# Second attention: weighted sums and what follows them one step later, the projection two; two of the gated layer's roots on GpSimd; the bias in the residual

## The chip, the cores and the metric

One core of a Trainium2 chip runs the whole kernel. The metric is the device time of one execution in microseconds. TensorE does the matmuls, VectorE and ScalarE read their results in PSUM, GpSimd works in SBUF alone, and SyncE issues the DMAs.

## The reference

Images are cut into patches, projected to 256 features and joined with text rows; then four layers follow, each with a residual. `S` = 164 rows per sample, 16 samples, 16 heads of 16.

```python
h = concatenate([tokens(x), txt], axis=1)
h = h + attention0(layernorm(h))          # q and k normalised per head
h = h + gated(layernorm(h))               # down(silu(gate(x)) * up(x)), 768 hidden
h = h + attention1(layernorm(h))          # the second attention, below
h = h + plain(layernorm(h))               # gelu, binarised weights, 1024 hidden

def attention1(x):
    xn = layernorm(x) * ln_gamma + ln_beta
    Q, K, V = heads(xn @ Wq.T), heads(xn @ Wk.T), heads(xn @ Wv.T)
    p = softmax(clip(Q @ K.T * 0.125, -10, 10))
    return x + 0.1 * (merge(p @ V) @ Wo.T + bo)
```

## The kernel before

The features lie on the partitions, and the 2624 rows are cut into eight tiles of `T` = 328 columns (two samples). Each layer goes over the eight tiles. Every engine has its program written out by hand, in the order in which it runs, and semaphores join them; an engine that waits holds everything behind it in its own program.

An attention goes over eight steps `i` of `NS` = 32 slots `g`, one tile per step, and each engine has a function for one slot: `pe_step`, `act_step`, `dve_step`; GpSimd and SyncE have one for a whole step (`pool_tile2`, `sp_tile`). In the second attention a slot is one block of scores: TensorE writes it to one of four banks (`scores`), VectorE clips it into SBUF (`clip`), which frees the bank. After four blocks, at g = 3, 7, 11, ..., ScalarE takes one exponential over the four (`exponentials`, ahead of all else in its slot). TensorE uses it in two halves (`weighted`), which `weighted_at` places by `LAG`: the sums of block t stand at g = 4t + 4 + LAG and two slots later. Everything that follows is placed by `LAG` as well: after two blocks ScalarE copies the far halves of the sums (`far_halves`), VectorE adds the halves and takes a reciprocal (`normalise`: L1120, L1123), shuffles and multiplies (`divide`: L1129, L1133), ScalarE rounds to 16 bits (`high_out`), GpSimd takes the rest (`low_out`, L1167). A step has four such groups n = 0 to 3; the late ones fall into the next step. Once all four of a tile are there, in the step after it, TensorE projects them (`project`, two halves k), ScalarE scales and adds the bias (`update1`), VectorE adds the residual (`update`), and the layer norm of the next layer begins (`norm_mean`, `dve_center`, `act_square`, `norm_var`; its root on GpSimd; `norm_back`). Between them stand the projections of the tile after next (`qk`, `copy_qk`, `high_qk`, `low_qk`, then a round trip through DRAM that SyncE issues) and the values of the next.

`claim` guards a bank of PSUM: whoever takes it waits until the one before has been read. Banks 0 and 1 are shared by `qk`, the values, the projection and the norms.

The gated layer's norm is normalised twice (`ln_z` for the residual, then once more for the attention). Its reciprocal roots are three Newton steps on VectorE in PSUM bank 0 (`root_first`, `steps`, `root_last`: L136, L138, L141, the spread over the rows L150). The norms of its last two tiles, 6 and 7 (`LAST - 1` and `LAST`), are worked in step 0 of the second attention, while the scores already run:

```python
def norm_var(self, pe, l):
    claim(pe, 0, self.ln.s["ln_root"], self.ln.NR * (l + 1))
    self.ln.pe_var(pe, l)
```

After the attention's last slot the plain layer begins, in slots (i, m), with the rest of the attention's last tile placed among its first: the remaining sums, `normalise` and `divide` n = 3, `high_out`, `dve_scale` of tile 6, and the projection of tile 7.

## Time and profile before

| | before |
|---|---|
| median of 3 runs | 901.87 us (901.24 to 905.17) |
| profiled execution | 899.96 us |
| its span, first to last instruction | 898.2 us |
| mean granted TensorE clock | 0.905 |
| busy: TensorE, VectorE, ScalarE, GpSimd | 747.3, 643.6, 516.8, 378.9 us |

The span is what the trace covers; the execution's own time is 1.8 us longer. Busy times are of the whole span, and the stages differ. The second attention's first clip is at 529.57 us of the span and its last ends at 787.79; the gated layer's norms end in between, and the plain layer fills the rest.

### The profile page before, as it was taken

How to read it: one execution, taken by the hardware profiler on the slowest of the kernel's cores; microseconds unless marked ns; L12 is line 12 of the kernel's file. 1: busy time of each engine (PE TensorE's matmuls, PEld its weight loads, DVE VectorE, ACT ScalarE, POOL GpSimd, SP SyncE). 2: the span in 40 equal slices, each digit the busy share in tenths (PEclk: the TensorE clock that was granted, in tenths of full speed). 3: DMA queues.
4: the chain of work that ended last, by engine and by line, in shares of the span. 5: the costliest groups of instructions: out<-in, count | busy, mean ns of one | idle time of the engine just before them, and what ended most of it. 6: DMA issues, size and time to landing. Idle time of an engine off the chain costs nothing.

```text
span 898.2 us, 17965 instructions
## 1 busy us (share of the span) xinstructions
PE 747.3 (83%) x6360; PEld 432.8 (48%) x6360; DVE 643.6 (72%) x1537; ACT 516.8 (58%) x1096; POOL 378.9 (42%) x612
## 2 busy tenths in 40 slices
PE   1966899889898988888889967787988988878996
PEld 1744645445554545335556743433434443345664
DVE  8875686767768686563776587789888788856443
ACT  2466565747476565454455654676777666554554
POOL 7413144546364641234454552223442433163654
PEclk9968979998999988589999996999889797798999
DMA  9004433223030321000000472325524540000111
GB/s 262 8 1 83 72 109 72 64 61 78 1 77 13 67 59 19 2 1 1 1 1 1 78 110 88 76 39 84 76 52 55 91 75 3 1 1 16 31 31 46
DMA packets 64857, 45.12 MB, mean 50 GB/s; under 512 B 9600, under 2 KB 63456, under 8 KB 64768
## 3 DMA queue, kind: packets, MB, share of 16 engines
q1 hardware_dynamic: 64768, 43.97, 24.7%
q8 instruction: 51, 0.84, 0.4%
q14 instruction: 38, 0.31, 0.1%
HBM read 30.34 MB, written 13.43 MB: 49 GB/s over the span
## 4 chain that ended last, share of the span: by engine, by line
PE 34%; issue 19%; DVE 19%; POOL 8%; ACT 6%; DMA 4%; SPq 3%; POOLq 0%; DVEq 0%; ACTq 0%
PE bank L932 5%; PE bank L1440 4%; POOL r L1742 4%; DVE pr L1112 4%; PE bank L915 4%; PE bank L885 4%; SPq L1195 3%; PE bank L953 3%; PE bank L831 3%; DVE rden L1123 2%; PE bank L249 2%; DMA ks<-bounce 2%; PE bank L865 2%; PE bank L1455 2%; DVE nd L1120 2%
## 5 line engine op out<-in xcount | busy, mean ns | idle before, releaser
L915 PE MATMUL bank<-qs,ks 114*128 114x328 f16 (+1 forms) x512 | 156.6, 336 | 23.9 <-DVE pr L1112 10.9
L932 PE MATMUL bank<-pr,vp 82*32 82x164 f32 x2048 | 138.5, 347 | 12.4 <-ACT pr L1011 11.9
L1008 ACT ACTIVATE pr<-bank 82x328 f32<-82x328 f32 x256 | 107.0, 437 | 70.6 <-PE bank L915 68.0
L1086 DVE TENSOR_REDUCE mx<-bank 82x3 f32<-82x492 f32 (+1 forms) x192 | 112.2, 600 | 49.1 <-PE bank L865 48.1
L1112 DVE TENSOR_SCALAR pr<-bank 82x328 f32<-82x328 f32 x256 | 113.2, 482 | 24.1 <-PE bank L915 23.9
L1167 POOL TENSOR_TENSOR ol<-on,oh 128x164 f16<-128x164 f32 x64 | 32.1, 501 | 220.4 <-ACT oh L1045 220.4
L1011 ACT ACTIVATE pr<-pr 82x1312 f32<-82x1312 f32 x64 | 82.9, 1295 | 37.0 <-DVE pr L1112 36.8
L915 PEld LDWEIGHTS bank<-qs,ks 114*128 114x128 f16 (+1 forms) x512 | 48.4, 102 | 80.1 <-DVE pr L1112 25.7
L865 PE MATMUL bank<-ks,qs 112*128 112x164 f16 x512 | 74.1, 253 | 13.6 <-DVE mx L1086 9.2
L932 PEld LDWEIGHTS bank<-pr,vp 82*32 82x32 f32 x2048 | 42.8, 114 | 87.3 <-issue 55.9
L1123 DVE RECIPROCAL rden<-nd 128x164 f32<-128x164 f32 x64 | 75.4, 1178 | 2.2
L1742 POOL TENSOR_TENSOR r<-r 128x328 f16<-128x328 f32 x64 | 52.0, 813 | 42.0 <-DVE r L1716 39.9
L1161 POOL TENSOR_TENSOR qkl<-qc,qkh 128x328 f16<-128x328 f32 x64 | 51.9, 824 | 39.1 <-ACT qkh L999 39.1
L1694 ACT ACTIVATE r<-bank,b_sb,alpha 128x328 f32<-128x328 f32 x64 | 39.9, 624 | 47.1 <-PE bank L1646 41.2
L865 PEld LDWEIGHTS bank<-ks,qs 112*128 112x128 f16 x512 | 41.9, 104 | 51.2 <-DVE mx L1086 29.5
L1568 POOL TENSOR_TENSOR r<-r 128x328 f16<-128x328 f32 x48 | 38.8, 809 | 64.2 <-ACT r L1503 63.7
L1716 DVE CAST r<-r 128x328 f16<-128x328 f32 x64 | 24.1, 376 | 48.6 <-ACT r L1694 48.0
L831 PE MATMUL bank<-xh,wqkv 128*128 128x328 f16 x256 | 51.2, 326 | 8.5 <-ACT qc L989 2.9
L1661 PE MATMUL bank<-r,late 128*128 128x328 f16 x256 | 48.1, 308 | 9.1 <-DVE r L1724 5.5
L1496 ACT ACTIVATE r<-bank 128x328 f32<-128x328 f32 x48 | 21.3, 444 | 53.8 <-PE bank L1440 53.8
L300 POOL TENSOR_TENSOR xl<-ln_xn,xh 128x656 f16<-128x656 f32 x24 | 34.6, 1440 | 36.1 <-ACT xh L296 36.1
L1525 DVE SCALAR_TENSOR_TENSOR r<-bank,r 128x328 f32<-128x328 f32 x48 | 23.9, 498 | 32.7 <-ACT r L1496 32.2
(228 smaller groups left out, 1617.7 us busy)
## 6 DMA issues: line engine op xcount, KB each, us to landing
qs<-bounce SPq DMA_DIRECT2D x112, 82.0 KB, 3.2
ks<-bounce SPq DMA_DIRECT2D x112, 82.0 KB, 3.9
bounce<-qkh SPq DMA_DIRECT2D x32, 164.0 KB, 2.4
bounce<-qkl SPq DMA_DIRECT2D x32, 164.0 KB, 2.8
out<-r SPq DMA_DIRECT2D x8, 320.0 KB
r<-in_txt SPq DMA_DIRECT2D x4, 512.0 KB, 9.9
r<-in_L_ffn_w SPq DMA_DIRECT2D x2, 1024.0 KB, 7.9
xs<-in_x SPq DMA_DIRECT2D x3, 576.0 KB, 7.4
```

The source lines that it names most:

```text
L831: m = pe.matmul(bank[b][:, 0:T], wqkv[wi][:, c, k * P:(k + 1) * P], xi[:, c, tile_cols(a)], start=(n == 0), stop=(n == 5))
L865: m = pe.matmul(self.maxb[u % 2][:, x * S:(x + 1) * S], qs_flat[par][hh][0:self.KR, q0:q0 + P], ks[par][0:self.KR, p0 + x, bb * S:(bb + 1) ...
L915: pe.matmul(self.score_bank(i, g)[:, 0:T].rearrange("p (h q) -> p h q", h=2), ks_flat[par][0:self.KX, k0:k0 + P], qs_pair[par][0:self.KX, ...
L932: m = pe.matmul(self.avb[c][32 * jj:32 * jj + 32, hh * S:(hh + 1) * S], vp[par][:, bb, kt, c * JJ + jj, hh, :], pr[:, t % PR, jj, hh * S:( ...
L1008: act.activation(pr[:, t % PR, jj, :], self.score_bank(i, g)[0:SH, 0:T], ACT.Exp, scale=DH ** -0.5).then_inc(s["ex"], 1)
L1011: act.activation(pr[:, t % PR, :, :], pr[:, t % PR, :, :], ACT.Exp).then_inc(s["ex"], 1)
L1086: v.tensor_reduce(mx[:, bb, qt, 8 * hh + p0:8 * hh + p0 + n], self.maxb[u % 2][0:SH, 0:n * S].rearrange("p (h k) -> p h k", h=n), AX.X, AL ...
L1112: v.tensor_scalar(pr[:, t % PR, jj, :], self.expb[g % self.ER][0:SH, 0:T], -10.0, 10.0, ALU.max, ALU.min).then_inc(s["cl"], 1)
L1123: v.reciprocal(rden[:, c, :], nd[:, c, 1, :]).then_inc(s["rd"], 1)
L1161: p.tensor_tensor(qkl[:, k, :], qc[:, k, :], qkh[:, k, :], ALU.subtract).then_inc(s["qlo"], 1)
L1661: mm = pe.matmul(bank[6 + k][:, 0:T], wt[:, KD * self.M + m * KD + k, :], x[:, m % self.HR, :], start=(m == 0 and n == 0), stop=(m == self ...
L1742: p.tensor_tensor(p_hl[:, m % self.HR, :], p_hid[:, m % 2, :], p_hh[:, m % self.HR, :], ALU.subtract).then_inc(s["hl"], 1)
```

## The change

- `LAG` of the second attention is 4 instead of 3: the weighted sums and what is placed by it come one slot later. The third `normalise` and `divide` of a step fall to slots 0 and 1 of the next, and those of the last tile into the plain layer's first slot.
- The projection moves by two slots (12, 13 to 14, 15), the update with it, and the mean from 15 to 17.
- The update multiplies by 0.1 and adds the residual in one instruction from PSUM; `update1` goes. The bias is added to the residual earlier (`bias`): for tiles 0 to 4 in the gated layer, for 5 to 7 in steps 1 to 3.
- The roots of the gated layer's tiles 6 and 7 are taken on GpSimd in SBUF (`pool_steps`); bank 0 is free once the variance has been read. Their other parts are placed anew in step 0.
- The four projections of tile 2 in step 0 stand at g = 18, 20, 22, 24 instead of all at 20.

```diff
                 root_guess(v, self.w["ve"][:, w], self.w["rstd"][:, w], self.s["ln_root"])
+            def pool_steps(self, p, n, half):
+                s, both = self.s, lambda buf: buf[:, :].rearrange("p (f j) -> p f j", f=2)
+                x, r, t = both(self.w["ve"]), both(self.w["rstd"]), both(self.w["t"])
+                for k in range(3):
+                    done = self.NR * n + 1 + 3 * k
+                    p.wait_ge(s["ln_root"], done)
+                    p.tensor_tensor(t, x, r, ALU.mult).then_inc(s["ln_root"], 1)
+                    p.wait_ge(s["ln_root"], done + 1)
+                    p.tensor_tensor(t, t, r, ALU.mult).then_inc(s["ln_root"], 1)
+                    p.wait_ge(s["ln_root"], done + 2)
+                    p.tensor_tensor(t, t, three_halves[:, :].unsqueeze(1).to_broadcast([P, 2, SH]), ALU.add).then_inc(half, 1)
+                    p.wait_ge(half, 3 * (n + 2 - NT) + k + 1)
+                    p.tensor_tensor(r, r, t, ALU.mult).then_inc(s["ln_root"], 1)
+                for f in range(2):
+                    self.wide(p, n, f)
...
                 self.KX = self.KR + 2 if self.first else self.KR
-                self.LAG = 2 if self.first else 3
+                self.LAG = 2 if self.first else 4
+                self.PROJ = 12 if self.first else 14
                 self.maxb = bank[2:4]
...
                 own = (("qsq", "qvar", "qve", "qroot", "qbc", "qn", "qa", "mm", "mx", "ml", "mt", "mtc", "mrow") if self.first
-                       else ("w_in", "cl", "up", "bo", "prep", "zero", "wt", "wcp"))
+                       else ("w_in", "cl", "bias", "bo", "prep", "zero", "wt", "wcp"))
                 self.s = semaphores("qk", "qc", "qhi", "qlo", "qout", "kout", "stk", "v", "vp", "sc", "ex", "av",
...
-            def update1(self, act, l, k):
-                s = self.s
-                act.wait_ge(s["pj"], 2 * l + k + 1)
-                if l:
-                    act.wait_ge(s["h"], 2 * l)
-                act.activation(upd[:, k, :], bank[1 - k][:, 0:T], ACT.Identity, scale=0.1, bias=bo01[:, k:k + 1]).then_inc(s["up"], 1)
+            def bias(self, act, l):
+                act.wait_ge(self.before.s["ln_res"], l + 1)
+                if l == 0:
+                    act.wait_ge(self.s["bo"], 1)
+                for k in range(KD):
+                    act.activation(hT[:, k, tile_cols(l)], hT[:, k, tile_cols(l)], ACT.Identity, bias=bo01[:, k:k + 1]).then_inc(self.s["bias"], 1)
...
                 else:
-                    v.wait_ge(s["up"], 2 * l + k + 1)
-                    v.tensor_tensor(hT[:, k, tile_cols(l)], hT[:, k, tile_cols(l)], upd[:, k, :], ALU.add).then_inc(s["h"], 1)
+                    v.wait_ge(s["bias"], 2 * l + 2)
+                    v.wait_ge(s["pj"], 2 * l + k + 1)
+                    v.scalar_tensor_tensor(out=hT[:, k, tile_cols(l)], in0=bank[1 - k][:, 0:T], scalar=0.1, in1=hT[:, k, tile_cols(l)],
+                                           op0=ALU.mult, op1=ALU.add).then_inc(s["h"], 1)
...
                 if i == 0:
-                    return dict(QK=(20, 20, 20, 20), HIGH=(24, 25, 26, 27), VAL=26)
+                    return dict(QK=(18, 20, 22, 24), HIGH=(20, 22, 24, 26), VAL=26)
                 return dict(QK=(1, 10, 18, 25), HIGH=(4, 13, 21, 28), VAL=6)
...
                     self.norm_back(pe, i - 2)
-                if i and g in (12, 13):
-                    self.project(pe, l, g - 12)
+                if i and g in (self.PROJ, self.PROJ + 1):
+                    self.project(pe, l, g - self.PROJ)
                 if self.first and has_a and g == 11:
...
                     self.ln.act_hi(act, i - 2)
-                if not self.first and i and g in (12, 13):
-                    self.update1(act, l, g - 12)
+                if not self.first and i in (1, 2, 3) and g == 13:
+                    self.bias(act, i + 4)
                 if has_a and g in w["HIGH"]:
...
                     self.copy_maxima(v, i, 1)
+                if i and not self.first and g < 2:
+                    (self.normalise, self.divide)[g](v, l, 2)
                 if i and g == 4 + self.LAG:
...
                     self.divide(v, l, 3)
-                if i and g in (13, 14):
-                    self.update(v, l, g - 13)
+                if i and g in (self.PROJ + 1, self.PROJ + 2):
+                    self.update(v, l, g - self.PROJ - 1)
                 if g in (12 + self.LAG, 20 + self.LAG, 28 + self.LAG):
                     self.normalise(v, i, (g - 12 - self.LAG) // 8)
-                    if g == 31:
-                        self.divide(v, i, (g - 12 - self.LAG) // 8)
                 if g in (13 + self.LAG, 21 + self.LAG, 29 + self.LAG) and g < NS:
...
                 self.att = att
-                self.s = semaphores("w_in", "cast", "turn", "wt", "up", "act", "hid", "hh", "hl", "dn", "h")
+                self.s = semaphores("w_in", "cast", "turn", "wt", "up", "act", "hid", "hh", "hl", "dn", "h", "half")
                 work = lnw | {"ve": bank[0][:, SH:3 * SH], "last": bank[0][:, SH:3 * SH], "t": bank[0][:, 3 * SH:5 * SH]}
                 self.ln = Norm(bank[0], True, twice=True, work=work, back=bank[1], before=att.ln, xc=[lnw["xc"], xc2])
+                self.tail = Norm(bank[0], True, twice=True, s=self.ln.s, back=bank[1], before=att.ln, xc=[lnw["xc"], xc2])
...
             def norm_var(self, pe, l):
-                claim(pe, 0, self.ln.s["ln_root"], self.ln.NR * (l + 1))
+                if l < NT - 2:
+                    claim(pe, 0, self.ln.s["ln_root"], self.ln.NR * (l + 1))
+                else:
+                    claim(pe, 0, self.ln.s["ln_ve"], l + 1)
                 self.ln.pe_var(pe, l)
...
                 self.ln.steps(v, l, range(0, 1))
+            def root_tail(self, v, l):
+                self.tail.dve_ve(v, l)
+                self.tail.dve_guess(v, l)
...
         att0.MEAN, att0.SPREAD = 16, 26
-        att1.MEAN, att1.SPREAD = 15, 27
+        att1.MEAN, att1.SPREAD = 17, 27
...
                         score_free = (ffn0.s["hid"], K0 * NT - 1 + g // 2) if i == 0 and g < 4 else None
-                        sum_free = (ffn0.s["h"], 2 * NT) if i == 0 and g == 7 else None
+                        sum_free = (ffn0.s["h"], 2 * NT) if i == 0 and g == 8 else None
                         att1.pe_step(pe, i, g, score_free, sum_free)
...
                             att0.ln.act_square(act, LAST)
+                        if i >= 3 and m == 3:
+                            att1.bias(act, i - 3)
                         if (i, m) == (2, 1):
...
                                 ffn0.affine_hi(act, LAST - 2)
-                            if g == 6:
+                            if g == 8:
                                 ffn0.ln.act_square(act, LAST)
-                            if g == 11:
+                            if g == 15:
                                 ffn0.affine_hi(act, LAST - 1)
-                            if g == 19:
+                            if g == 31:
                                 ffn0.affine_hi(act, LAST)
...
                             if g == 1:
-                                ffn0.root_first(v, LAST - 1)
-                            if g == 2:
-                                ffn0.ln.steps(v, LAST - 1, range(1, 2))
-                            if g == 3:
-                                ffn0.root_last(v, LAST - 1)
-                            if g == 5:
+                                ffn0.root_tail(v, LAST - 1)
+                            if g == 7:
                                 ffn0.ln.dve_center(v, LAST)
-                            if g == 8:
+                            if g == 12:
                                 ffn0.ln.dve_scale(v, LAST - 1)
-                            if g == 10:
+                            if g == 14:
                                 ffn0.ln.dve_scale2(v, LAST - 1)
-                            if g == 11:
-                                ffn0.root_first(v, LAST)
-                            if g == 12:
-                                ffn0.ln.steps(v, LAST, range(1, 2))
-                            if g == 13:
-                                ffn0.root_last(v, LAST)
-                            if g == 16:
+                            if g == 15:
+                                ffn0.root_tail(v, LAST)
+                            if g == 25:
                                 ffn0.ln.dve_scale(v, LAST)
-                            if g == 18:
+                            if g == 30:
                                 ffn0.ln.dve_scale2(v, LAST)
...
                         if (i, m) == (0, 0):
-                            att1.normalise(v, LAST, 3)
-                            att1.divide(v, LAST, 3)
+                            for n in (2, 3):
+                                att1.normalise(v, LAST, n)
+                                att1.divide(v, LAST, n)
                             att1.ln.dve_scale(v, LAST - 1)
...
                     else:
-                        for l in (LAST - 2, LAST - 1):
-                            ffn0.ln.pool_residual(p, l)
-                            ffn0.ln.pool_lo(p, l)
+                        ffn0.ln.pool_residual(p, LAST - 2)
+                        ffn0.tail.pool_steps(p, LAST - 1, ffn0.s["half"])
+                        ffn0.ln.pool_lo(p, LAST - 2)
+                        ffn0.ln.pool_residual(p, LAST - 1)
+                        ffn0.tail.pool_steps(p, LAST, ffn0.s["half"])
+                        ffn0.ln.pool_lo(p, LAST - 1)
                         att1.low_out(p, 0, 0)
+                        att1.low_qk(p, 2, range(4))
+                        att1.low_out(p, 0, 1)
                         ffn0.ln.pool_residual(p, LAST)
                         ffn0.ln.pool_lo(p, LAST)
-                        att1.low_out(p, 0, 1)
-                        att1.low_qk(p, 2, range(4))
```

## Rows read from the trace of the kernel before

**Rows 1.** Stretches: us; busy us (count) of PE, PEld, DVE, ACT, POOL; clock, DMA.
```profile
529.57:577.18 47.61, 32.00 (x263) 15.60 (x263) 34.96 (x90) 24.91 (x40) 13.72 (x13) 0.82 0.40 86
577.18:787.79 210.61, 177.57 (x1634) 86.77 (x1634) 182.31 (x419) 139.30 (x245) 71.11 (x136) 0.88 0.34 56
761.88:787.79 25.91, 21.50 (x190) 8.36 (x182) 23.45 (x57) 14.84 (x23) 6.16 (x12) 0.75 0.01 2
```
**Rows 2.** VectorE's groups in steps 1 to 7 (577.18 to 787.79).
```profile
L1112 DVE TENSOR_SCALAR pr<-bank 82x328 f32<-82x328 f32 x224 | 98.6, 482 | 17.5 <-PE bank L915 17.3
L1123 DVE RECIPROCAL rden<-nd 128x164 f32<-128x164 f32 x27 | 31.8, 1178 | 0.9
L1120 DVE SCALAR_TENSOR_TENSOR nd<-bank,half_lo,far 128x328 f32<-128x328 f32 x28 | 15.5, 552 | 7.5 <-ACT far L1030 7.5
L1144 DVE TENSOR_TENSOR hT<-hT,ln_z 128x328 f32<-128x328 f32 x14 | 9.5, 677 | 0.0
L1133 DVE TENSOR_TENSOR on<-nd,rown 128x164 f32<-128x164 f32 x28 | 9.3, 332 | 1.0
L1129 DVE STREAM_SHUFFLE rown<-rden 128x164 f32<-128x164 f32 x27 | 8.9, 330 | 0.0
```
**Rows 3.** The chain that ended last, 778 to 782: start us, us, what.
```profile
778.67 1.23 DVE pr L1112 x3
779.90 0.02 issue
779.93 1.31 ACT pr L1011
```
**Rows 4.** The timeline just behind it: start us, us, instruction [idle before <-releaser].
```profile
781.13 0.66 ACT L1030 ACTIVATE far<-bank,half_hi 128x164 f32<-128x164 f32 x2
781.82 0.56 DVE L1120 SCALAR_TENSOR_TENSOR nd<-bank,half_lo,far 128x328 f32<-128x328 f32 x1 [0.31 <-ACT far L1030]
```
**Rows 5.** Waits in steps 1 to 7: us in total, times, longest.
```profile
PEld bank L932 <- ACT pr L1011: 17.5, 23, 1.7
```
**Rows 6.** The timeline of step 0.
```profile
538.38 2.52 PE L185 MATMUL bank<-hT,ones_d 128*128 128x328 f32 x4 [5.45 <-DVE ln_wide L150]
563.21 0.73 PE L831 MATMUL bank<-xh,wqkv 128*128 128x328 f16 x4 [1.88 <-ACT qc L989]
565.95 0.49 DVE L1112 TENSOR_SCALAR pr<-bank 82x328 f32<-82x328 f32 x1 [6.11 <-PE bank L915]
```
**Rows 7.** Groups with shapes apart: L136 in step 0, the others over the span.
```profile
L136 DVE TENSOR_TENSOR bank<-bank,ln_rstd 128x164 f32<-128x164 f32 x6 | 2.0, 327 | 0.1
L150 DVE TENSOR_TENSOR ln_wide<-spread_in,bank 128x328 f32<-128x328 f32 x16 | 7.2, 493 | 0.3
L1140 DVE SCALAR_TENSOR_TENSOR hT<-bank,hT 128x328 f32<-128x328 f32 x16 | 7.8, 486 | 1.2 <-PE bank L953 1.2
L1167 POOL TENSOR_TENSOR ol<-on,oh 128x164 f16<-128x164 f32 x64 | 32.1, 501 | 220.4 <-ACT oh L1045 220.4
L150 POOL TENSOR_TENSOR ln_wide<-spread_in,ln_rstd 128x328 f32<-128x328 f32 x14 | 11.5, 822 | 1.1
```
**Rows 8.** The timeline where the plain layer begins.
```profile
794.33 0.89 DVE L264 TENSOR_TENSOR ln_xn<-ln_xc,bank 128x328 f32<-128x328 f32 x2
799.80 0.73 PE L1661 MATMUL bank<-r,late 128*128 128x328 f16 x4 [1.57 <-POOL r L1742]
```
**Rows 9.** The timeline near the last clips, 786 to 788.
```profile
786.08 1.71 DVE L1112 TENSOR_SCALAR pr<-bank 82x328 f32<-82x328 f32 x4
786.25 0.36 POOL L136 TENSOR_TENSOR ln_t<-ln_ve,ln_rstd 128x82 f32<-128x82 f32 x1 [0.73 <-DVE ln_rstd L128]
786.68 0.36 POOL L138 TENSOR_TENSOR ln_t<-ln_t,ln_rstd 128x82 f32<-128x82 f32 x1
```
**Rows 10.** ScalarE's groups: the gated layer's first activation; `update1`.
```profile
L1496 ACT ACTIVATE r<-bank 128x328 f32<-128x328 f32 x48 | 21.3, 444 | 53.8 <-PE bank L1440 53.8
...
L1037 ACT ACTIVATE ln_z<-bank,bo 128x328 f32<-128x328 f32 x14 | 7.5, 534 | 5.8 <-PE bank L953 5.6
```

More of the change, by code:

```diff
@@ L948, in project @@
                 pe.wait_ge(s["olo"], 4 * l + 4)
-                claim(pe, 1 - k, s["h" if self.first else "up"], 2 * l + k + 1)
+                claim(pe, 1 - k, s["h"], 2 * l + k + 1)
                 n = 0
@@ L1836, in _ @@
                                 ffn0.norm_var(pe, LAST - 1)
-                            if g == 5:
+                            if g == 7:
                                 ffn0.norm_mean(pe, LAST)
-                            if g == 8:
+                            if g == 12:
                                 ffn0.norm_back(pe, LAST - 1)
-                            if g == 10:
+                            if g == 13:
+                                ffn0.norm_var(pe, LAST)
+                            if g == 14:
                                 ffn0.norm_back2(pe, LAST - 1)
-                            if g == 11:
-                                ffn0.norm_var(pe, LAST)
-                            if g == 16:
+                            if g == 25:
                                 ffn0.norm_back(pe, LAST)
-                            if g == 18:
+                            if g == 30:
                                 ffn0.norm_back2(pe, LAST)
@@ L1850, in _ @@
                             ffn1.pe_turn(pe, 2 * (i - 3) + g // 29)
-                att1.weighted_at(pe, LAST, NS + 1)
+                for n in range(2):
+                    att1.weighted_at(pe, LAST, NS + 2 * n)
                 for i in range(NT):
@@ L1856, in _ @@
                         if i == 0 and m == 0:
-                            att1.weighted_at(pe, LAST, NS + 3)
-                            att1.weighted_at(pe, LAST, NS + 5)
+                            att1.weighted_at(pe, LAST, NS + 4)
+                            att1.weighted_at(pe, LAST, NS + 6)
                             att1.norm_back(pe, LAST - 1)
@@ L1963, in _ @@
                             att1.high_out(act, LAST, 3)
-                        if i == 0 and m in (6, 7):
-                            att1.update1(act, LAST, m - 6)
                         if (i, m) == (1, 2):
@@ L2034, in _ @@
                             if g == 1:
[L2035 to L2040 removed]
+                                ffn0.root_tail(v, LAST - 1)
+                            if g == 7:
                                 ffn0.ln.dve_center(v, LAST)
[L2042 removed]
+                            if g == 12:
                                 ffn0.ln.dve_scale(v, LAST - 1)
[L2044 removed]
+                            if g == 14:
                                 ffn0.ln.dve_scale2(v, LAST - 1)
[L2046 to L2052 removed]
+                            if g == 15:
+                                ffn0.root_tail(v, LAST)
+                            if g == 25:
                                 ffn0.ln.dve_scale(v, LAST)
[L2054 removed]
+                            if g == 30:
                                 ffn0.ln.dve_scale2(v, LAST)
```

10 lines of the change are left out of this document (removed).

## The prediction

> **What bounds the kernel now.** I read the waits first, then busy time by step of the second attention, its VectorE groups, and at last the chain of waits inside single steps. The kernel has no one bound: each stage has its own. Seven steps of the second attention take 210.61 us, 30 us each, and the step before them, which still finishes the gated layer, takes 47.61 us [rows 1]. In the seven, VectorE is busy for 182.31 us (87%), TensorE for 177.57, ScalarE for 139.30 and GpSimd for 71.11 [rows 1]. VectorE's 28.3 idle us are 17.3 of waiting for scores, 7.5 of waiting for `far` ahead of `normalise`, and 3.5 of small gaps [rows 2]. So whatever makes VectorE wait longer in these steps is paid there unless it takes the place of those 28.3 us. TensorE meanwhile waits 17.5 us for exponentials [rows 5], and this is what a later weighted sum can take away.
>
> One loop matters most. VectorE clips four scores at 0.43 us each [rows 9], ScalarE takes one exponential of the four, TensorE uses it. The reader is to see in [rows 3] that the exponential starts 0.03 us after its last clip and runs 1.31 us, and in [rows 4] what happens where `far` stands right behind an exponential in ScalarE's queue: the exponential starts at 779.93, `far` at 781.13, and `normalise` on VectorE only at 781.82. From the end of the clip to `normalise` that is 1.92 us.
>
> **The change part by part.** *The second attention's lag, 3 to 4.* Exponentials stand on ScalarE at g = 3, 7, 11, ... of a step, ahead of everything else at that g. With lag 3 `far_halves` stood at g = 6, 14, 22, 30, between them. With lag 4 it stands at 7, 15, 23, 31: behind an exponential each time, one that needs the clip of the same g. `normalise` follows at g = 0, 8, 16, 24 on VectorE with one clip between (0.43). So each `normalise` now has a forced wait of 1.92 - 0.43 = 1.5 us; the one at g = 16 has also the two updates in front (0.49 each [rows 7], L1140 is the same form) and waits 0.5. That is 3 x 1.5 + 0.5 = 5.0 us per step, 35 us over seven steps, where 7.5 was waited before. Queued behind the waiting `normalise` on VectorE are the next clips, behind those the scores (TensorE's ring has four banks), the exponential and the sums. `high_out` moves to g = 3, 11, 19, 27 and stands behind an exponential too; behind it come GpSimd's `low_out` and the projection, which moves by two, from 12 to 14, so it meets them about where it did.
>
> VectorE's own work in the seven steps: fourteen updates fall from 0.677 [rows 2] to 0.49, -2.7 us. Step 7 takes over one `normalise` and `divide` (0.55 + 1.18 + 0.33 + 0.33 = 2.4 [rows 2]), because each step now starts with the third one of the step before it and step 0 has two, not three: +2.4. So VectorE needs 182.0 busy + 35 forced + 3.5 small gaps = 220.5 us even if every wait for scores goes: +9.9. If all 17.3 us of them stay it is +27.2. TensorE loses its 17.5 us of waiting and gets ahead while VectorE stands, so most must go; I keep a quarter: **+14.2** (bounds +9.9 and +27.2 if the wait is on the path).
>
> *The bias* leaves ScalarE's `update1` (0.53 us twice a step [rows 10], off VectorE's path) for the gated stage, where tiles 0 to 4 take two Identity activations each. ScalarE waits there 1.1 us per slot for TensorE (53.8 over 48 [rows 10]), which hides them; uncovered, ten at 0.53 would be 5.3 us. In steps 1 to 3 the other six stand before an exponential: **+0.3**, bounds 0 and 5.3.
>
> *The roots on GpSimd.* In step 0 VectorE loses 18 root instructions of 0.33 and four spreads of 0.49 [rows 7]: 7.9 us, and the third `normalise` with its `divide`, 2.4. Busy 34.96 [rows 1] becomes 24.7. On GpSimd a root is twelve instructions of 0.50 (L1167 has the size 128x164) with 0.07 between two of them (786.25 + 0.36 to 786.68 [rows 9]), then a spread of 0.82 [rows 7]: 7.7 us from the guess to the broadcast, twice. GpSimd has the time, and the low halves of tiles 5 and 6 that queue behind it aren't used before steps 3 and 4. `norm_var` of the two tiles now frees bank 0 once the variance is read, so TensorE's 5.45 us ahead of the mean [rows 6] go. The four `qk` at g = 20, for which VectorE stood 6.11 us while TensorE waited for ScalarE's copies [rows 6], are spread over 18 to 24; three share bank 1 and still wait for a copy. The roots move no DMA; the earlier low halves of tile 2 let its round trip start earlier on SP, and step 2 is a step away.
>
> What VectorE will still wait in step 0, walked in order of g: 1.5 at the start for the gated layer's last sums; 2.5 at g = 12 for GpSimd's first root (it needs 7.7, VectorE is there after eleven clips, an update and a centering less what stood before the guess, some 5 to 6); 3.0 forced ahead of two `normalise`; 2.2 for the copies between the `qk`; 2.8 for the other broadcasts and the values that queue for bank 1. That is 12.0, so 36.7 us in place of 47.61: **-10.9**. The floor is TensorE's 32.00 busy [rows 1], -15.6; if all the 12.65 old idle stays beside 3.0 new, it is -7.2.
>
> A rule speaks against this part. One root instruction takes 0.50 on GpSimd against 0.33 on VectorE, 1.5 times as long [rows 7]. The Trainium skill, "GPSIMD Engine Reference", section "Engine selection", keeps elementwise work on VectorE, since GpSimd is about 2 times slower with two inputs. By its factor twelve instructions would take an estimated 12 x 0.16 = 1.9 us more and, waited for at g = 12, the sum would be 1.9 higher; the rows decide.
>
> *The end of the stage.* The third `normalise` and `divide` of the last tile now come behind the last layer's first `high`, ahead of the fourth. Before, the fourth started right after it and the normalised tile was scaled at 794.33 [rows 8]. Now 2.4 us of VectorE, a `high_out` (0.33) and the two `far` (0.66 [rows 4]) come in between; ScalarE's next GELU and VectorE's next `high` queue behind, and TensorE, which already waits for GpSimd at 799.80 [rows 8], gets them later: **+3.3**, less the little that TensorE can make up; bounds 0 and 3.4.
>
> **Sum.** -10.9 + 14.2 + 0.3 + 3.3 = +6.9 on the profiled execution's 899.96 us: 906.9. That execution lies 1.9 below the median of 901.87, so I forecast 901.87 + 6.9 = **908.8**.
>
> **The rivals.** *The lag does what it is for.* If VectorE isn't what ends the steps where `normalise` waits, the forced waits fall into time that TensorE needs anyway, and half of the waits for scores go as well: the seven steps change by -2.7 + 2.4 - 8.6 = -8.9, and the sum is -10.9 - 8.9 + 0.3 + 3.3 = -16.2: 885.7. The waits of 17.5 us [rows 5] speak for it, and the values, `qk` and projections on TensorE between g = 6 and 15, behind which one of the four waits can hide. The 87% and, above all, step 7 speak against it: it has neither `qk` nor values, and VectorE is busy for 23.45 of its 25.91 us [rows 1]. It decides from the point where the seven steps grow by less than 10.9 - 3.6 = 7.3 us together. *Only the least is paid:* all waits for scores go, +9.9, and step 0 reaches -13: +0.5, 902.4, no change. *The worst:* the forced waits come on top of the old ones, +27.2, and step 0 gains 7.2: +23.6, 925.5.
>
> *GpSimd's roots hold VectorE up.* If each of their 17.0 us (24 x 0.57 and four spreads) stopped VectorE, step 0 would lose its gain: 908.8 + 17.0 = 925.8. Against it, four clips took 1.71 us, the usual 0.43 each, while GpSimd ran root steps [rows 9]. The Trainium skill, "Perfetto Trace Analysis", section "Optimizing Scalar/DVE Operations", warns that moving work between the two might not help since they share an SBUF read port; these clips read PSUM, and the trace shows no such loss on them.
>
> **How the numbers follow.** Half a per cent, 4.5 us, is about what a measurement here can tell from no change. Forecast (904 to 917): 0.50, of which a tenth of all lies inside 906.4; least paid, or near it: 0.19; the lag works: 0.18; the worst: 0.10; GpSimd holds VectorE: 0.03. So faster 0.18, same 0.29, slower 0.53. The range leaves out the outer half of the lag's case and most of the last two: 894 to 919; the forecast's own is 904 to 917.
>
> **What would show it.** Right: in steps 1 to 7 VectorE's wait for `far` ahead of `normalise` rises from 7.5 us to near 35 and its wait for scores falls below 10; step 7 takes about 31 us; no step of the second attention but step 0 is shorter; TensorE's wait for exponentials nearly goes. Step 0 takes 34 to 40 us, with no root instruction on VectorE. The scaling ahead of the last layer moves about 3 us later behind the last clip. It is wrong if `far` is found ahead of the exponential in time, if `normalise` waits while clips are not due, or if step 0 keeps more than 40 us.

## The result and the profile after

The changed kernel takes 937.03 us (median of four runs, 930.3 to 940.52); the kernel before, run beside it, 901.96. The ratio is 1.037, 95% interval 1.031 to 1.044: slower, in the direction of the forecast and by far more than its 908.8, outside its range (894 to 919). The profiled execution took 930.3 us, 30.3 more than that of before. It is the fastest of the four, so the trace below accounts for 30.3 of the 35.1 us between the medians. All ratios leave out executions in the chip's slower state, which are two of the ten of the first experiment below and no others.

The stretches of the changed kernel, step 0, steps 1 to 7 and step 7, with the columns of [rows 1]:

```profile
526.07:566.92 40.85, 32.01 (x243) 15.73 (x244) 26.07 (x64) 20.26 (x33) 27.92 (x40) 0.79 0.46 98
566.92:813.49 246.57, 193.94 (x1652) 92.63 (x1654) 181.36 (x423) 137.18 (x242) 70.00 (x133) 0.84 0.31 48
780.01:813.49 33.48, 26.41 (x201) 9.38 (x201) 25.11 (x61) 14.83 (x23) 8.66 (x19) 0.65 0.01 1
```

The second attention begins 3.5 us earlier than before, step 0 is 6.8 us shorter, steps 1 to 7 are 36.0 longer, and what follows takes 115.0 in place of 110.4, 4.6 more: -3.5 - 6.8 + 36.0 + 4.6 = +30.3. The first term is not the change's to explain: the kernels below start this stage between 527 and 537 us, one of them at 533.0 with nothing changed ahead of it. The one part of the change that lies ahead, the bias, is taken up further down.

VectorE's groups in steps 1 to 7, for [rows 2]: clip, `normalise`, `update`.

```profile
L1130 DVE TENSOR_SCALAR pr<-bank 82x328 f32<-82x328 f32 x225 | 98.6, 480 | 23.1 <-PE bank L932 22.7
L1138 DVE SCALAR_TENSOR_TENSOR nd<-bank,half_lo,far 128x328 f32<-128x328 f32 x28 | 15.6, 558 | 39.9 <-ACT far L1047 39.9
L1163 DVE SCALAR_TENSOR_TENSOR hT<-bank,hT 128x328 f32<-128x328 f32 x14 | 6.8, 484 | 0.0
```

VectorE is busy for 181.36 us, where 182.0 was forecast, and idle for 65.2: 39.9 for `far` (35 forecast), 22.7 for scores (4.3 forecast, 17.3 before). The waits of the same stretch (total, times, longest) name what else is new (PEld is TensorE's loading of weights):

```profile
PEld bank L949 <- ACT pr L1028: 11.2, 19, 0.8
PE bank L970 <- POOL ol L1187: 9.6, 7, 1.8
```

TensorE waits less for exponentials, 11.2 in place of 17.5 [rows 5], and this is what later sums do. The last line is one that was hardly there (0.5 us before): the projection (L970) waits for `low_out` once in each of the seven steps.

The chain of waits in one step shows the loop of [rows 3] with the new pieces in it: exponential, `far`, `normalise`, reciprocal, and only then the next clip.

```profile
711.15 1.28 ACT pr L1028
712.43 0.57 ACT far L1047 x2
713.01 0.03 issue
713.03 0.57 DVE nd L1138
713.60 0.02 issue
713.63 1.18 DVE rden L1141
```

The timeline shows why the same wait, 1.5 where ScalarE is free, is up to 3.3 ahead of `normalise` at g = 24:

```profile
699.96 2.52 DVE L1130 TENSOR_SCALAR pr<-bank 82x328 f32<-82x328 f32 x6
700.49 1.30 ACT L1028 ACTIVATE pr<-pr 82x1312 f32<-82x1312 f32 x1 [1.48 <-DVE pr L1130]
701.69 0.32 ACT L1063 ACTIVATE oh<-on 128x164 f16<-128x164 f32 x1
...
701.92 0.73 ACT L204 ACTIVATE ln_sq<-ln_xc 128x656 f32<-128x656 f32 x1
...
702.56 0.46 ACT L1016 ACTIVATE qkh<-qc 128x328 f16<-128x328 f32 x1
702.92 0.57 ACT L1657 ACTIVATE late<-bank 128x512 f16<-128x512 f32 x1
...
703.40 1.28 ACT L1028 ACTIVATE pr<-pr 82x1312 f32<-82x1312 f32 x1
...
704.59 0.66 ACT L1047 ACTIVATE far<-bank,half_hi 128x164 f32<-128x164 f32 x2
...
705.28 0.56 DVE L1138 SCALAR_TENSOR_TENSOR nd<-bank,half_lo,far 128x328 f32<-128x328 f32 x1 [2.80 <-ACT far L1047]
```

The six clips are those of g = 19 to 24 and end at 702.48, the one of g = 23 some 0.43 earlier. Its exponential could start there and starts at 703.40, because `high_out`, the square, `high_qk` and a turned weight's copy stand in front of it. The square follows the mean, so it too came behind the exponential of g = 19 with the change. `far` and `normalise` inherit the 1.35 us.

And the projection, in the timeline of the step that follows:

```profile
725.06 1.30 ACT L1028 ACTIVATE pr<-pr 82x1312 f32<-82x1312 f32 x1 [0.83 <-DVE pr L1130]
...
726.26 0.32 ACT L1063 ACTIVATE oh<-on 128x164 f16<-128x164 f32 x1
726.66 0.49 POOL L1187 TENSOR_TENSOR ol<-on,oh 128x164 f16<-128x164 f32 x1 [7.17 <-ACT oh L1063]
727.21 0.73 PE L970 MATMUL bank<-oh,wpro 128*128 128x328 f16 x4 [1.42 <-POOL ol L1187]
...
728.40 0.50 DVE L1130 TENSOR_SCALAR pr<-bank 82x328 f32<-82x328 f32 x1 [1.34 <-PE bank L932]
```

`high_out` stands behind the exponential of g = 11, `low_out` behind `high_out`, the projection behind `low_out`, and behind the projection on TensorE the score of g = 15, for which VectorE stands 1.34 us. TensorE cannot have written that score earlier: its program has the projection in front. Added up by slot, 13.1 of the 22.7 us that VectorE waits for scores lie ahead of the clips of g = 15 (11.3) and 16 (1.8), whose scores come right behind the two halves of the projection.

### The profile page after: what moved, and what is told of

It is laid out like the page before. It is cut to its first block, busy times and chain, and to the rows that moved or that the text cites. A ratio compares the mean times of both kernels' runs of the same rounds, so it can differ in the third digit from the quotient of the medians.

```text
span 928.5 us, 17973 instructions
## 1 busy us (share of the span) xinstructions
PE 758.3 (82%) x6360; PEld 435.8 (47%) x6360; DVE 634.9 (68%) x1515; ACT 513.7 (55%) x1096; POOL 393.0 (42%) x640
## 4 chain that ended last, share of the span: by engine, by line
PE 28%; DVE 21%; issue 19%; ACT 10%; POOL 9%; DMA 4%; SPq 3%; POOLq 0%; ACTq 0%; DVEq 0%
DVE rden L1141 5%; PE bank L1461 4%; POOL r L1770 4%; DVE pr L1130 4%; PE bank L902 3%; SPq L1215 3%; ACT pr L1028 3%; PE bank L970 3%; PE bank L949 2%; PE bank L848 2%; DVE nd L1138 2%; DMA ks<-bounce 2%; PE bank L932 2%; ACT far L1047 2%; PE bank L1476 2%
## 5 line engine op out<-in xcount | busy, mean ns | idle before, releaser
L932 PE MATMUL bank<-qs,ks 114*128 114x328 f16 (+1 forms) x512 | 162.2, 336 | 43.3 <-DVE pr L1130 29.2
L882 PE MATMUL bank<-ks,qs 112*128 112x164 f16 x512 | 70.8, 244 | 18.1 <-DVE mx L1104 11.2
L1138 DVE SCALAR_TENSOR_TENSOR nd<-bank,half_lo,far 128x328 f32<-128x328 f32 x64 | 35.4, 554 | 48.3 <-ACT far L1047 48.3
L1722 ACT ACTIVATE r<-bank,b_sb,alpha 128x328 f32<-128x328 f32 x64 | 39.9, 623 | 46.8 <-PE bank L1674 41.2
L1596 POOL TENSOR_TENSOR r<-r 128x328 f16<-128x328 f32 x48 | 38.8, 809 | 63.1 <-ACT r L1527 62.6
L882 PEld LDWEIGHTS bank<-ks,qs 112*128 112x128 f16 x512 | 39.8, 101 | 53.7 <-DVE mx L1104 31.0
L848 PE MATMUL bank<-xh,wqkv 128*128 128x328 f16 x256 | 51.8, 330 | 10.6 <-ACT late L1657 3.5
L902 PE MATMUL bank<-wqkv,xh 128*82 128x256 f16 x256 | 46.8, 314 | 3.3 <-DVE ln_z L281 2.4
```

Of the source, the lines that this page charges most:

```text
L848: m = pe.matmul(bank[b][:, 0:T], wqkv[wi][:, c, k * P:(k + 1) * P], xi[:, c, tile_cols(a)], start=(n == 0), stop=(n == 5))
L882: m = pe.matmul(self.maxb[u % 2][:, x * S:(x + 1) * S], qs_flat[par][hh][0:self.KR, q0:q0 + P], ks[par][0:self.KR, p0 + x, bb * S:(bb + 1) ...
L902: m = pe.matmul(bank[to][0:SH, kt * D:(kt + 1) * D], xi[:, c, bass.ds(b * T + bb * S + kt * SH, SH)], wqkv[wi][:, c, 2 * D:3 * D], start=( ...
L932: pe.matmul(self.score_bank(i, g)[:, 0:T].rearrange("p (h q) -> p h q", h=2), ks_flat[par][0:self.KX, k0:k0 + P], qs_pair[par][0:self.KX, ...
L1138: v.scalar_tensor_tensor(out=nd[:, c, :, :], in0=self.avb[c][:, 0:2 * S].rearrange("p (y q) -> p y q", y=2), scalar=half_lo[:, 0:1], in1=f ...
```

## The experiments

Two suspects are the places of `far_halves` and of `high_out` behind the exponential in ScalarE's slots (the order theory); the rivals are the later sums themselves, the later `normalise` and `divide` on VectorE, and the new roots and bias. The number of each run is its median, then its ratio to the kernel before in the same set of runs (900.7, 902.05, 899.06 and 900.78 us); the ratio and its 95% interval are taken over all the executions and not from the two medians. "Steps 1 to 7" and the waits are those of its one profiled execution; two kernels below with the same program in step 0 differ there by 1.1 us (35.76 and 36.86), so less than that is not read as a difference.

**`far_halves` ahead of the exponential**, in the changed kernel:

```diff
+                if i and g == 3 + self.LAG:
+                    self.far_halves(act, l, 3)
+                if g in (11 + self.LAG, 19 + self.LAG, 27 + self.LAG):
+                    self.far_halves(act, i, (g - 11 - self.LAG) // 8)
                 self.exponentials(act, i, g)
-                if i and g == 3 + self.LAG:
-                    self.far_halves(act, l, 3)
-                if g in (11 + self.LAG, 19 + self.LAG, 27 + self.LAG):
-                    self.far_halves(act, i, (g - 11 - self.LAG) // 8)
```

> The changed kernel with one order turned round: in a slot of the second attention ScalarE runs far_halves ahead of the exponential instead of behind it. If the order in the slot is the cause, VectorE's wait for far ahead of normalise in steps 1 to 7 falls from 39.9 us to under 12, the seven steps shorten from 246.6 us to 215 to 225, and the kernel takes 905 to 915 us; the projection's wait for GpSimd's low halves (9.6 us on TensorE) stays. If it is the sums' later slot itself, or the roots on GpSimd, nothing of this changes and it stays at 930 to 940 us.

898.47 us, 0.996 (0.992 to 1.000): faster than the order theory had it, though the wait for `far` fell a little less. Steps 1 to 7 take 216.86 us, 29.7 less than in the changed kernel, 26.9 of it from that wait; the waits for scores and for the projection mostly stay. `act_step` serves both attentions, so this edit and the next two turn the order round in the first attention too; the second starts at 527.20, 529.72 and 532.33 us in them, no earlier than in the changed kernel, so what they gain is not from there.

```profile
DVE pr L1130 <- PE bank L932: 20.9, 23, 2.4
...
DVE nd L1138 <- ACT far L1047: 13.0, 12, 2.1
PE bank L970 <- POOL ol L1187: 6.9, 7, 1.5
```

**`far_halves` and `high_out` ahead of it:** the lines above, and those of `high_out` with them.

> As e1_far_first, and high_out too ahead of the exponential of its slot. If the order is the cause, the projection's wait for low_out falls from 9.6 us to under 4 as well, and the kernel takes 895 to 907 us, 5 to 10 under e1_far_first. If the order isn't, 930 to 940 us.

891.87 us, 0.989 (0.985 to 0.993), again below what was expected. Steps 1 to 7: 207.84. The projection's wait is gone from the list, and VectorE's wait for scores falls to 13.8:

```profile
DVE pr L1130 <- PE bank L932: 13.8, 22, 1.8
...
DVE nd L1138 <- ACT far L1047: 10.4, 11, 1.9
```

**`high_out` alone ahead of it,** `far_halves` left behind:

> The changed kernel with high_out alone set ahead of the exponential in ScalarE's slot; far_halves stays behind it. If the exponential in front of high_out holds up low_out, the projection and so the scores behind it on TensorE, TensorE's wait for low_out goes from the list, VectorE's wait for scores falls from 22.7 us to 12 to 15, the wait for far stays at 35 to 42, and steps 1 to 7 take 232 to 238 us: 917 to 928 in all. If the waits for scores follow from VectorE standing for far, they stay above 20 and the time stays at 930 to 940.

921.73 us, 1.020 (1.014 to 1.026). Steps 1 to 7: 231.66, 14.9 less than in the changed kernel. The wait for `far` is all there and the wait for scores falls below what it was before the change:

```profile
DVE nd L1138 <- ACT far L1047: 41.4, 28, 3.1
...
DVE pr L1130 <- PE bank L932: 7.0, 11, 1.2
```

So the waits for scores did not follow from VectorE standing for `far`. Ahead of g = 15 and 16 they are 0.6 us in place of 13.1. Of the 36.0 us in steps 1 to 7, the place of `high_out` carries 14.9 and the other 21.1 are left with `far` in its late place; both together, undone above, give 38.7. The two don't add: with `far` already ahead, `high_out` was worth 9.0.

**One of the two in the kernel before:** `far_halves` one slot later there, behind the exponential of g = 7, 15, 23, 31, everything else untouched.

```diff
-                if i and g == 3 + self.LAG:
+                late = self.LAG + (0 if self.first else 1)
+                if i and g == 3 + late:
                     self.far_halves(act, l, 3)
-                if g in (11 + self.LAG, 19 + self.LAG, 27 + self.LAG):
-                    self.far_halves(act, i, (g - 11 - self.LAG) // 8)
+                if g in (11 + late, 19 + late, 27 + late):
+                    self.far_halves(act, i, (g - 11 - late) // 8)
```

> The kernel before with one thing changed: the second attention's far_halves one slot later on ScalarE, behind the exponential of g = 7, 15, 23, 31, with normalise left where it was on VectorE. The order theory: each normalise now stands 1.92 us less what TensorE needed anyway, four times a step, so the wait for far ahead of normalise rises from 7.5 us to between 40 and 54, steps 1 to 7 take 240 to 260, and the time is 930 to 950. The theory that the later sums cost the time: far moves alone, the sums stay, and it stays within 5 us of 901.

952.85 us, 1.054 (1.046 to 1.062), 2.9 above the range and the cost at full price: here no clip lies between, four waits of 1.92 in seven steps are 53.8 us, and 23 of the 27 waits on record are 1.93 to 1.96.

```profile
DVE nd L1120 <- ACT far L1030: 53.7, 27, 2.9
...
DVE pr L1112 <- PE bank L915: 12.9, 21, 1.8
```

Steps 1 to 7 don't rise by all 46 of these: they take 253.07, 42.5 more than before, as the waits for scores give 4.4 back. Step 0, which has three `normalise`, takes 5.0 more (52.64).

**The sums alone back at lag 3,** the rest of the changed kernel kept:

```diff
+                self.WLAG = 2 if self.first else 3
...
-                t, q = divmod(g - 4 - self.LAG, 4)
+                t, q = divmod(g - 4 - self.WLAG, 4)
...
```

> The changed kernel with the weighted sums alone back at lag 3; far_halves, normalise, divide, high_out and the projection stay where the change puts them. If the order of far_halves and the exponential is the cause, the sums' place changes little: 925 to 940 us, and the wait for far stays at 35 to 40 us. If the later sums are the cause, it comes back to 900 to 912 us.

930.38 us, 1.034 (1.027 to 1.042): within the spread of the changed kernel's runs. The later sums didn't cost the time. The split between the two waits was missed: 26.6 for `far` and 33.7 for scores in steps 1 to 7, which take 244.77, against 246.57. The two together are 60.3 us against 62.6: with the sums one slot earlier VectorE stands for the scores where it stood for `far`, and little of the idle time goes.

**Everything back at lag 3** (projection at 12, mean at 15), with the roots on GpSimd and the bias in the residual kept:

```diff
-                self.LAG = 2 if self.first else 4
-                self.PROJ = 12 if self.first else 14
+                self.LAG = 2 if self.first else 3
+                self.PROJ = 12
...
-        att1.MEAN, att1.SPREAD = 17, 27
+        att1.MEAN, att1.SPREAD = 15, 27
```

> The changed kernel with the second attention's lag back at 3, the projection at 12 and the mean at 15; the roots on GpSimd, the bias in the residual and the update from PSUM stay. If the lag and the order that comes with it carry the whole loss, this is faster than the kernel before: step 0 about 40 us against 47.6, the seven steps 205 to 212, 888 to 898 us in all. If the roots on GpSimd or the bias cost time, it stays above 905 us.

887.01 us, 0.987 (0.981 to 0.993), a little below what was expected. Step 0 and steps 1 to 7:

```profile
532.42:569.30 36.88, 29.89 (x263) 14.99 (x263) 28.11 (x68) 23.59 (x38) 28.02 (x40) 0.91 0.49 116
569.30:774.23 204.93, 167.50 (x1630) 84.15 (x1634) 178.86 (x419) 135.83 (x240) 71.47 (x137) 0.94 0.34 56
```

Step 0 is 10.7 us shorter than before, steps 1 to 7 are 5.7 shorter. The other parts of the change are worth about one per cent (0.7 to 1.9), and the lag hid it.

**The bias alone,** in the kernel before: `update1` gone, two Identity activations a tile earlier, `update` from PSUM, as in the change's diff.

> The kernel before with the bias in the residual alone: no update1, two Identity activations a tile earlier, update straight from PSUM. If a good part of what the changed kernel gains beside the order is here, steps 1 to 7 fall by 3 to 6 us (update 0.677 to 0.49 fourteen times, less work on ScalarE) and the time is 895 to 899. If the activations in the gated layer's slots are paid for there, the stage ahead ends 2 to 5 us later and the time is 900 to 903.

899.26 us, 0.996 (0.993 to 0.999), between the two ranges. Steps 1 to 7 take 206.30 us, 4.3 less than before, with VectorE busy for 179.18 us in place of 182.31; step 0 is 47.58, as before. So the bias gives what it saves on VectorE and a little more, and the 10.7 us in step 0 of the kernel at lag 3 are the moved roots, with the `qk` and norms spread around them; how they divide between these was not separated.

**Sums and ScalarE's copies at lag 3, VectorE's `normalise` and `divide` left at lag 4,** so that each `far` is a slot ahead of its `normalise`. To the edit of the sums comes, and likewise for the first `far_halves` and for `high_out`:

```diff
+                self.WLAG = self.ELAG = 2 if self.first else 3
...
-                if g in (11 + self.LAG, 19 + self.LAG, 27 + self.LAG):
-                    self.far_halves(act, i, (g - 11 - self.LAG) // 8)
+                if g in (11 + self.ELAG, 19 + self.ELAG, 27 + self.ELAG):
+                    self.far_halves(act, i, (g - 11 - self.ELAG) // 8)
...
```

> The changed kernel with the weighted sums, far_halves and high_out back at lag 3 and VectorE's normalise and divide left at lag 4, so that every far is a slot ahead of its normalise and between two exponentials. The order theory: the wait for far ahead of normalise falls below 5 us, steps 1 to 7 take 196 to 205 us and the time is 879 to 887, at or below that of the kernel at lag 3 throughout (887.0). If VectorE's later part is itself what costs (one normalise pushed to the next step), steps 1 to 7 take over 215 us and the time is above 897.

888.69 us, 0.985 (0.979 to 0.992). The wait for `far` falls to 4.5 us and steps 1 to 7 take 205.20, no less than with all at lag 3, where it was 9.9: the saved waits come back as waits for scores, 17.7 against 13.4.

```profile
DVE pr L1131 <- PE bank L933: 17.7, 31, 1.2
DVE nd L1139 <- ACT far L1048: 4.5, 7, 1.3
```

The time misses the expected 879 to 887 by the end of the stage, 115.13 us from the last clip on against 109.6 at lag 3. **The same with the last tile's third `normalise` and `divide` back in step 7:**

```diff
+                if i == LAST and not self.first and g == NS - 1:
+                    self.normalise(v, i, 2)
+                    self.divide(v, i, 2)
...
-                            for n in (2, 3):
+                            for n in (3,):
```

> The kernel with sums and ScalarE's copies at lag 3 and VectorE's part at lag 4, and the third normalise and divide of the last tile back at the end of step 7, as before. If these two ahead of the last layer's fourth high are what made the end of the stage longer, the tail falls from 115.1 us to 109 to 111, step 7 grows by some 2.4, and the time is 884 to 887. If the tail's length comes from somewhere else, it stays at 114 to 116 and the time is 889 to 892.

884.73 us, 0.982 (0.978 to 0.987), with 109.55 us behind the last clip. It is the lowest median here, but its interval meets that of lag 3 throughout (0.981 to 0.993). Step 7 takes 29.14 us, where it took 29.04, so the two cost nothing there: the expected 2.4 was a miss.

**The projection at g = 17 and 18,** in the changed kernel, to let TensorE come to it when `low_out` is done:

```diff
-                self.PROJ = 12 if self.first else 14
+                self.PROJ = 12 if self.first else 17
...
-        att1.MEAN, att1.SPREAD = 17, 27
+        att1.MEAN, att1.SPREAD = 20, 29
```

> The changed kernel with the projection at g = 17 and 18 instead of 14 and 15, its updates at 18 and 19, the mean at 20 and the spread at 29; far_halves and high_out stay behind the exponential. If high_out behind the exponential costs by making TensorE stand at the projection ahead of scores that VectorE is due to clip, TensorE's wait for low_out goes, VectorE's wait for scores falls from 22.7 us to below 12; the updates no longer cover the normalise at g = 16, so the wait for far rises from 39.9 to 42 to 48; steps 1 to 7 take 233 to 240 us and the time is 918 to 929. If high_out costs through what is queued behind it on ScalarE, the waits for scores stay above 18 and the time is at 935 or above.

957.35 us, 1.063 (1.059 to 1.067): slower still, and a miss. The wait for `low_out` is gone, but the `qk` of g = 18 takes a bank that the projection holds, and TensorE now stands there.

```profile
DVE pr L1130 <- PE bank L932: 43.8, 25, 3.8
...
PE bank L848 <- DVE hT L1163: 23.2, 5, 5.1
```

**The same with the third and fourth `qk` at g = 22 and 26** (their high parts at 24 and 29):

> As the kernel with the projection at g = 17 and 18, but with the third and fourth qk at g = 22 and 26, so that no qk waits for a bank that the projection holds. If high_out behind the exponential costs by making TensorE stand at the projection, TensorE's waits for low_out and, at the qk, for the update are both gone, VectorE waits less than 14 us for scores, for far 42 to 48, steps 1 to 7 take 233 to 241 us and the time is 918 to 930. If high_out costs through what is queued behind it on ScalarE, the waits for scores stay above 18 and the time is at 935 or above.

945.16 us, 1.053 (1.044 to 1.061), a second miss. The wait at the `qk` is gone and has turned into one of the mean, for the same update:

```profile
DVE pr L1130 <- PE bank L932: 31.2, 25, 3.4
PE bank L185 <- DVE hT L1163: 25.4, 7, 4.4
```

By their times and waits for scores these two runs agree with the rival of their own expectations, that `high_out` costs through what is queued behind it on ScalarE; by TensorE's list they don't test it, since a stand of the same kind had come back each time. What they show is a row of doses. TensorE's waits at L970, L848 and L185 for `low_out` or the update sum to 3.8 us with `high_out` ahead, 12.5 in the changed kernel, 25.4 in the second of these two and 29.1 in the first; VectorE's waits for scores are, in the same order, 7.0, 22.7, 31.2 and 43.8; `far` stands late in all four. And VectorE's waits move with the stand: in the first they lie ahead of g = 19 (19.0 us), right behind the `qk` that waits, and g = 21 (14.5), right behind the mean; in the second ahead of g = 21 (17.9). So 12.5 of the 15.7 us of waits for scores that the place of `high_out` makes (22.7 against 7.0) lie right behind the projection, at g = 15 and 16, and TensorE's stand there is the main way. The other 3.2 lie in other slots, and whether they come from what ScalarE does later stays open.

## Why the prediction missed

**The term that failed** is that of steps 1 to 7: +14.2 forecast, +36.0 measured, above even its upper bound of 27.2. Of the 23.4 us by which the profiled execution missed the sum (30.3 against 6.9), 21.8 are here: 18.4 of waits for scores and 4.9 of forced waits, less 1.5 of work and small gaps. The mechanism in it, a `normalise` forced to wait behind an exponential, was right; what was put on the other side was wrong. "TensorE loses its 17.5 us of waiting and gets ahead while VectorE stands, so most must go; I keep a quarter": the waits for scores did not fall from 17.3 to 4.3, they rose to 22.7. The bound had taken them as something that could stay but not grow.

**Why they grew** lies in a sentence of the same part, that the projection "moves by two, from 12 to 14, so it meets them about where it did". `high_out` moved by one slot and behind an exponential, which needs the clip of its own g, so `low_out` is ready 1.31 + 0.32 + 0.49 = 2.1 us behind that clip, besides the gaps between them. TensorE, which gets no more than four scores ahead of the clips, stands before the projection by then (9.6 us in the seven steps), with the next score behind it. With `high_out` ahead of the exponential the waits for scores are 7.0 us, below the 10 that the prediction named, and steps 1 to 7 are +21.1, inside its bounds. TensorE had the time to get ahead, as the sentence said, but its program put the late projection in front of the next score.

**The forced waits.** 35 us forecast, 39.9 measured. The price of one, 1.92 us from clip to `normalise` and 1.5 with a clip between, holds, as the kernel before with `far` late shows. The one of g = 16 was counted at 0.5 and is 0.55 in five of the seven steps, nothing in the others. That of g = 24 was counted at 1.5 and takes 1.96 to 3.3, because the exponential is itself late (the timeline at 703.40); it was costed from a step where ScalarE was free. These are 18.5 us in place of 10.5 and more than the whole excess. At g = 0 and 8 the waits lie between 0.4 and 2.3.

**Step 0.** -10.9 forecast, -6.8 measured, 0.4 outside the bounds, which is less than two executions differ by. VectorE was busy for 26.07 us in place of 24.7 and idle for 14.8 in place of 12.0. The rows that answer to [rows 6], ahead of them GpSimd's two spreads of the first root and TensorE's broadcast:

```profile
536.34 1.59 POOL L150 TENSOR_TENSOR ln_wide<-spread_in,ln_rstd 128x328 f32<-128x328 f32 x2
537.30 1.43 PE L266 MATMUL bank<-ln_wide,bcast 128*128 128x328 f32 x2 [2.49 <-POOL ln_wide L150]
...
538.84 0.90 DVE L281 TENSOR_TENSOR ln_z<-late,bank 128x328 f32<-128x328 f32 x2 [3.64 <-PE bank L266]
...
552.47 0.90 DVE L1130 TENSOR_SCALAR pr<-bank 82x328 f32<-82x328 f32 x2 [1.91 <-PE bank L932]
554.92 0.56 DVE L1138 SCALAR_TENSOR_TENSOR nd<-bank,half_lo,far 128x328 f32<-128x328 f32 x1 [1.55 <-ACT far L1047]
...
560.50 0.50 DVE L1130 TENSOR_SCALAR pr<-bank 82x328 f32<-82x328 f32 x1 [1.14 <-PE bank L932]
562.05 0.50 DVE L1130 TENSOR_SCALAR pr<-bank 82x328 f32<-82x328 f32 x1 [1.06 <-PE bank L932]
563.73 0.50 DVE L1130 TENSOR_SCALAR pr<-bank 82x328 f32<-82x328 f32 x1 [1.18 <-PE bank L932]
```

The first broadcast was waited for 3.64 us (2.5 forecast): GpSimd's root and the spread that the broadcast needs took from 529.10 to 537.16, 8.1 us where 7.7 was counted, as nine of the twelve root instructions take 0.53 us instead of 0.50, and TensorE's broadcast, 1.43 us, comes on top. The `qk` cost 1.1 to 1.2 each instead of 2.2 together. And the order costs here too: step 0 takes 37.73 us with both copies ahead of the exponential and 36.88 at lag 3. The -10.7 of the latter is close to the forecast's number by luck: the forecast had 3.0 of forced waits in it that the kernel at lag 3 doesn't have.

**The end of the stage:** +3.3 forecast, +4.6 measured, above its bound of 3.4. The scaling ahead of the last layer comes 10.6 us behind the last clip (824.11 - 813.49), against 6.5 before. The cause is the one named: without the third `normalise` and `divide` there, 5.6 us go (115.13 to 109.55).

**The bias:** +0.3 forecast; the kernel that has it alone is 0.4% faster, so the saving of 2.7 on VectorE, counted with the steps, is real. The ten activations in the gated stage are hidden: from its first activation to the first clip it takes 131.77 us with them and 131.80 without, at the same granted clock of 0.97.

**The rivals.** "The lag does what it is for" fell as it was argued: TensorE's waits for exponentials went down by 6.3 us and the steps still grew. Even with both copies moved ahead, the lag brings nothing: 207.84 us in steps 1 to 7 against 204.93 at lag 3. "The worst", the forced waits on top of the old ones, was the mechanism nearest to what happened, with a chance of 0.10; it too was too small. GpSimd's roots did not hold VectorE up: step 0 is shortest in the kernels that have them there.

**The signs.** As named, the wait for `far` came near 35 (39.9), no later step is shorter and no root instruction is left on VectorE. Against the names, the waits for scores are not below 10 (22.7), step 7 takes 33.5 us and not about 31, TensorE's waits for exponentials stay at 11.2, and step 0 with 40.85 is above the 40 that was to show the prediction wrong.

## What to carry to other kernels

Ask of a delayed step where it stands in each engine's program, not only when its data are there: a copy of 0.3 to 0.7 us that falls behind a 1.3 us activation makes its reader wait for that activation and for all that holds it up. Where a stall is moved, the waits of the other kind don't give way by themselves: an engine that "gets ahead" does so only as far as the next instruction in its program that needs the late result. Split a change into its parts before judging it; here two gains of 0.4% and, by difference, about 0.9% stood beside a loss of about 5%.

## What the hardware showed

VectorE's last multiply of `divide`, which reads both inputs from SBUF, takes 0.33 us alone and up to 1.12 beside GpSimd's work, in the changed kernel:

```profile
571.34 1.12 DVE L1151 TENSOR_TENSOR on<-nd,rown 128x164 f32<-128x164 f32 x1
...
698.50 0.33 DVE L1151 TENSOR_TENSOR on<-nd,rown 128x164 f32<-128x164 f32 x1
...
819.87 0.84 DVE L1151 TENSOR_TENSOR on<-nd,rown 128x164 f32<-128x164 f32 x1
```

```profile
570.86 1.43 POOL L317 TENSOR_TENSOR xl<-ln_xn,xh 128x656 f16<-128x656 f32 x1 [5.66 <-ACT xh L313]
...
819.71 0.81 POOL L1770 TENSOR_TENSOR r<-r 128x328 f16<-128x328 f32 x1
```

Of the 32 such multiplies, the five that begin while a GpSimd instruction has 0.34 us or more left end 0.19 us after that instruction does (819.71 + 0.81 = 820.52, 819.87 + 0.84 = 820.71); the other 27 take 0.33. The clips, which read PSUM, take 0.48 us in the mean whether GpSimd works beside them or not. The Trainium skill, "GPSIMD Engine Reference", section "1. Specifications", says that the two engines contend where VectorE has two SBUF inputs; this trace agrees, with 0.2 to 0.8 us more for each of the five. What `update` saved is of this kind. In the kernel before it had two SBUF inputs and took 0.677 us in the mean [rows 2], which is 0.48 to 0.50 or, where it began beside GpSimd's work, 0.90 to 0.97; with one input in PSUM it takes 0.484.

```profile
619.42 0.48 DVE L1144 TENSOR_TENSOR hT<-hT,ln_z 128x328 f32<-128x328 f32 x1
...
620.84 0.90 DVE L1144 TENSOR_TENSOR hT<-hT,ln_z 128x328 f32<-128x328 f32 x1
```

TensorE's busy time in steps 1 to 7 rose from 177.57 to 193.94 us, with 18 matmul records more out of 1652 (step 0 has 20 fewer, as the sums come later), at a granted clock of 0.84 in place of 0.88. It was 0.94 and 167.50 us at lag 3 and 0.76 and 206.31 us with the projection at 17. In these four, the longer the stage took, the longer TensorE's own work took. How much of the lost time is this and not the waits themselves was not separated. A low clock alone doesn't make VectorE wait for scores: with `far` late in the kernel before it was 0.81, TensorE was busy for 193.61 us, and these waits were 12.9.
